# A graph attention stage: masked sums by source tile, three flat tiles beside the tables, stores on ScalarE, statistics in two parts

**Trace summary.** How to read it: one execution, slowest core, us unless ns; L and a number is a source line. 1 busy time by engine, 2 the same in 40 slices (tenths; PEclk the granted TensorE clock), 3 DMA queues, 4 the chain that set the end, 5 groups by cost and what they waited for, 6 DMA issues and landing times.

```text
span 995.3 us, 15827 instructions
## 1 busy us (share of the span) xinstructions
PE 913.5 (92%) x6293; PEld 528.0 (53%) x6294; DVE 587.8 (59%) x1185; ACT 387.4 (39%) x589; POOL 20.0 (2%) x51
## 2 busy tenths in 40 slices
PE   4779999999989999999999999998579998868998
PEld 3556554454445445544554455444268988844543
DVE  6995542256625587534354444784777499985522
ACT  7441421051104112434433433663166399735200
POOL 4000000000000000000000000110000000000000
PEclk9899999999999999999999999998989999979999
DMA  5131032201070223033212211000011011043011
GB/s 203 33 64 23 1 128 53 53 1 43 30 171 2 94 45 63 1 109 51 44 68 50 52 34 43 1 1 1 3 52 37 18 53 54 2 124 82 1 53 53
DMA packets 81442, 49.65 MB, mean 50 GB/s; under 512 B 74960, under 2 KB 74960, under 8 KB 79312
## 3 DMA queue, kind: packets, MB, share of 16 engines
q1 hardware_dynamic: 80208, 43.37, 17.1%
q10 hardware_dynamic: 1152, 5.12, 1.4%
HBM read 27.46 MB, written 2.66 MB: 30 GB/s over the span
## 4 chain that ended last, share of the span: by engine, by line
PE 71%; DVE 20%; ACT 6%; issue 2%; POOL 1%; DMA 0%; DVEq 0%; ACTq 0%
PE ps L1516 34%; PE ps L1412 29%; PE ps L1617 5%; DVE AH L872 3%; DVE AH L1180 2%; DVE HN L869 2%; DVE HT L1180 1%; PE ps L1633 1%; DVE WV L770 1%; PE ps L1384 1%; ACT HT L615 1%; DVE HN L1191 1%; DVE HN L1193 1%; DVE HN L1196 1%; DVE X L1199 1%
## 5 line engine op out<-in xcount | busy, mean ns | idle before, releaser
L1412 PE MATMUL ps<-AT,HN 125*128 125x417 bf16 (+1 forms) x1680 | 306.9, 344 | 17.8 <-DVE HN L1231 12.2
L1412 PEld LDWEIGHTS ps<-AT,HN 125*128 125x128 f16 (+1 forms) x1680 | 164.5, 99 | 157.1 <-DVE HN L1231 11.6
L1516 PE MATMUL ps<-WV,HT 128*128 128x512 f16 x840 | 192.8, 379 | 0.0
L1516 PE MATMUL ps<-WV,HN 128*128 128x512 f16 x840 | 192.8, 379 | 0.0
L1516 PEld LDWEIGHTS ps<-WV,HN 128*128 128x128 f16 x840 | 82.3, 98 | 99.0
L1516 PEld LDWEIGHTS ps<-WV,HT 128*128 128x128 f16 x840 | 81.8, 98 | 96.8
L578 ACT CAST HN<-WV 128x417 f16<-128x417 f32 (+1 forms) x84 | 45.2, 538 | 182.2 <-DVE WV L935 182.2
L770 DVE SCALAR_TENSOR_TENSOR WV<-ps,unscale,BB 125x512 f32<-125x512 f32 x70 | 52.5, 750 | 106.6 <-PE ps L1516 103.6
L943 DVE TENSOR_TENSOR HN<-WV,HN 128x417 f16<-128x417 f32 (+1 forms) x84 | 49.9, 594 | 70.5 <-ACT HN L578 70.5
L935 DVE TENSOR_TENSOR WV<-ps,INV 128x417 f32<-128x417 f32 (+1 forms) x84 | 49.4, 589 | 62.6 <-PE ps L1412 51.3
L1384 PE MATMUL ps<-AH,HN 128*128 128x260 bf16 (+22 forms) x468 | 49.6, 256 | 18.9 <-DVE AH L872 18.9
(11 more groups left out here) (232 smaller groups left out, 942.4 us busy)
## 6 DMA issues: line engine op xcount, KB each, us to landing
RW<-weights SPq DMA_DIRECT2D x16, 1024.0 KB, 6.2
HN<-score_rows ACTq DMA_DIRECT2D x8, 625.0 KB, 3.7
X<-x SPq DMA_DIRECT2D x5, 512.0 KB, 6.6
out<-X SPq DMA_DIRECT2D x10, 256.0 KB, 2.0
BB<-biases SPq DMA_DIRECT2D x7, 256.0 KB, 3.6
HT<-HN SPq DMA_TRANSPOSE x70, 3.1
WV<-edges SPq DMA_DIRECT2D x1, 313.0 KB, 3.0
iota<-biases SPq DMA_DIRECT2D x1, 256.0 KB, 7.9
```

The lines of the kernel that those rows point to most:

```text
L1412: ins = nc.tensor.matmul(agg[:, 0, 512 * i:512 * i + hi - lo], HP[0:P, k, w, bass.ds(128 * f, 128)], counts[0:P, k, lo:hi], start=(start a ...
L1516: ins = nc.tensor.matmul(out_ap, node_columns(s, w, k, m), weights16[s][:, v, k, :], start=(i == 0), stop=(i == len(pairs) - 1))
```

**Starting point.**

- time, median of 3 runs: 997.1 us (996.07 to 997.54)
- profiled execution: 997.43 us, span 995.3 us
- busy: PE, DVE, ACT over the span: 913.5 us (92%), 587.8 us (59%), 387.4 us (39%)
- mean granted TensorE clock: 0.978
- flat sums (L1617), idle of PE ahead of them: 11.4 us, ended by the tables of VectorE (L1105)
- 800 to 820 us: PE, DVE, ACT busy: 18.42, 18.90, 19.54 of 20 us
- 880 to 900 us: PE, DVE, ACT busy: 11.44, 18.29, 12.48 of 20 us, granted clock 0.66

**Computes.**

```python
h = jnp.maximum(_layernorm(x, axis=-1), 0.0)
x = x + _L2_gnn_ref(h, edge_index, L2_gnn_Ws, L2_gnn_Wb, L2_gnn_a_w, L2_gnn_a_b)
h = jnp.maximum(_layernorm(x, axis=-1), 0.0)
x = x + _L3_gnn_ref(h, src, dst, 0, L3_gnn_W_self, L3_gnn_W_neigh, L3_gnn_b)
...
# _L2_gnn_ref
for h in range(Ws.shape[0]):            # 8 heads, 512 -> 64
    Wx = x @ Ws[h] + Wb[h]
    d = Wx.shape[-1]
    s = Wx[v_tgt] @ a_w[h, :d] + Wx[v_src] @ a_w[h, d:] + a_b[h]
    s = jax.nn.leaky_relu(s, negative_slope=0.2)
    alpha = _segment_softmax(s, v_tgt, n)
    outs.append(jax.ops.segment_sum(alpha[:, None] * Wx[v_src], v_tgt, num_segments=n))
return jnp.stack(outs, axis=1).reshape(n, -1)
```

**Patch.** Flat sums of the first three target tiles go source by source, each as soon as that source's table is there; the other seven follow tile by tile, in banks given by a list, and ScalarE instead of VectorE stores them. The masks of head 0 begin during the tables. The masked sums of heads 0 to 6 have the source tile as the outer loop and the target tile as the inner one, and a mask buffer comes free source tile by source tile; head 7 keeps target tiles outside. The addition of a head comes behind a listed mask and takes both groups of banks in common operations where it can, and gives PSUM free before its last four operations. The statistics of the first 384 columns are taken ahead of head 6's addition or behind it, those of the last 128 in the tail; a factor is moved into the variance's operation.

```diff
+FIRST = 3
+FLAT_SLOT = [0, 1, 2, 3, 0, 2, 1, 0, 2, 3]
+FLAT_STORED = [max([j + 1 for j in range(t) if FLAT_SLOT[j] == FLAT_SLOT[t]], default=0) for t in range(T)]
+EARLY = (4, 6, 8)
+MASKS_AT = [1, 1, 1, 1, 2, 2, 2, 2, 2, 3]
+MASKS_BY = [len(EARLY) + sum(MASKS_AT[:i]) for i in range(T + 1)]
+POST_AFTER = [9, 8, 6, 5, 3, 2]
+SPLIT = 6 * DH
...
-            return ps[:, 2 * (t % 4):2 * (t % 4) + 2, 0:260]
+            return ps[:, 2 * FLAT_SLOT[t]:2 * FLAT_SLOT[t] + 2, 0:260]
...
                 act.wait_ge(s_rows[h % 2], 16 * (h // 2 + 1))
                 if h >= 2:
-                    act.wait_ge(s_unit, T * (h - 1))
+                    act.wait_ge(s_unit, T * (h - 2) + k + 1)
                 nc.scalar.activation(mask(h, k)[0:P, 0:N], rows[0:P, h % 2, :], ACT.Relu, bias=fac[0:P, 4, k, h:h + 1]).then_inc(s_r, 1)
 
+            def store_flat(t):
+
+                act.wait_ge(s_bt, t + 1)
+                nc.scalar.copy(WX[0:P, t, :, :].rearrange("p (b h) n -> p b (h n)", b=2), base_of(t)[0:P]).then_inc(s_be, 1)
+
             def attention():
-                act.wait_ge(s_wx, T)
                 load_rows(0)
                 load_rows(1)
+                j = 0
+                for i in range(T):
+                    table_high(i)
+                    if i in EARLY:
+                        act.wait_ge(s_wx, T)
+                        excess(0, j)
+                        j += 1
+                act.wait_ge(s_one, 1)
                 for i in range(T):
                     table_high(T + i)
-                    excess(2 * i // T, 2 * i % T)
-                    excess(2 * i // T, 2 * i % T + 1)
-                    if i in (HALF - 1, T - 1):
-                        load_rows(2 + i // HALF)
+                    for _ in range(MASKS_AT[i]):
+                        excess(j // T, j % T)
+                        j += 1
+                        if j % T == 0:
+                            load_rows(1 + j // T)
+                    if i > 0:
+                        store_flat(i - 1)
+                store_flat(T - 1)
                 for h in range(2, HEADS):
...
-            def add_head(h, group, fl):
-
-                q, nq, nr = group
-                a, b = 3 * q, 3 * q + nq * nr
-                sums = sums_of(h, q, nq, nr)
-                of = lambda ap: ap.rearrange("p (q r) n -> p q r n", r=nr)
-                sh = of(SH[0:P, a:b, :])
-                dve.wait_ge(s_unit, T * h + b)
-                fl(nc.vector.tensor_tensor(sh, of(WX[0:P, a:b, h, :]), sums[:, :, :, 1, :], ALU.subtract))
-                fl(nc.vector.tensor_tensor(SH[0:P, a:b, :], SH[0:P, a:b, :], fac[0:P, 3, a:b, h].unsqueeze(2).broadcast_to([P, b - a, 65]),
+            def add_head(h, groups, fl):
+                lo, hi = 3 * groups[0][0], 3 * groups[-1][0] + groups[-1][1] * groups[-1][2]
+                all_of = SH[0:P, lo:hi, :]
+                def regions(group):
+                    q, nq, nr = group
+                    a, b = 3 * q, 3 * q + nq * nr
+                    of = lambda ap: ap.rearrange("p (q r) n -> p q r n", r=nr)
+                    return of(SH[0:P, a:b, :]), of(WX[0:P, a:b, h, :]), sums_of(h, q, nq, nr), b - a
+                dve.wait_ge(s_unit, T * h + hi)
+                for group in groups:
+                    sh, wx, sums, _ = regions(group)
+                    ins = nc.vector.tensor_tensor(sh, wx, sums[:, :, :, 1, :], ALU.subtract)
+                fl(ins)
+                fl(nc.vector.tensor_tensor(all_of, all_of, fac[0:P, 3, lo:hi, h].unsqueeze(2).broadcast_to([P, hi - lo, 65]), ALU.mult))
+                for group in groups:
+                    sh, _, sums, n = regions(group)
+                    nc.vector.tensor_tensor(sh, sh, sums[:, :, :, 0, :], ALU.add).then_inc(s_post, n)
+                dve.wait_ge(s_post, T * h + hi)
+                fl(nc.vector.tensor_scalar(den[0:P, lo:hi], SH[0:P, lo:hi, DH], 1e-30, kinv[0:P, h:h + 1], ALU.max, ALU.mult))
+                fl(nc.vector.reciprocal(den[0:P, lo:hi], den[0:P, lo:hi]))
+                fl(nc.vector.tensor_tensor(SH[0:P, lo:hi, 0:DH], SH[0:P, lo:hi, 0:DH], den[0:P, lo:hi].unsqueeze(2).broadcast_to([P, hi - lo, DH]),
                                            ALU.mult))
-                fl(nc.vector.tensor_tensor(sh, sh, sums[:, :, :, 0, :], ALU.add))
-                fl(nc.vector.tensor_scalar(den[0:P, a:b], SH[0:P, a:b, DH], 1e-30, kinv[0:P, h:h + 1], ALU.max, ALU.mult))
-                fl(nc.vector.reciprocal(den[0:P, a:b], den[0:P, a:b]))
-                fl(nc.vector.tensor_tensor(SH[0:P, a:b, 0:DH], SH[0:P, a:b, 0:DH], den[0:P, a:b].unsqueeze(2).broadcast_to([P, b - a, DH]),
-                                           ALU.mult))
-                to = X[0:P, a:b, DH * h:DH * h + DH]
-                nc.vector.tensor_tensor(to, to, SH[0:P, a:b, 0:DH], ALU.add).then_inc(s_post, b - a)
-                dve.wait_ge(s_post, T * h + b)
+                to = X[0:P, lo:hi, DH * h:DH * h + DH]
+                fl(nc.vector.tensor_tensor(to, to, SH[0:P, lo:hi, 0:DH], ALU.add))
 
             def edge_weights_masked():
                 fl = Chain(dve, s_fin).link
                 dve.wait_ge(s_one, 1)
-                dve.wait_ge(s_tdw, 16)
                 weighted(T)
+                done = 0
                 for t in range(T):
                     if t + 1 < T:
                         weighted(T + t + 1)
                     dve.wait_ge(s_pr, T + t + 1)
                     table_low(T + t)
-                    masked_counts(2 * t)
-                    masked_counts(2 * t + 1)
-                    dve.wait_ge(s_bt, t + 1)
-                    nc.vector.tensor_copy(WX[0:P, t, :, :].rearrange("p (b h) n -> p b (h n)", b=2), base_of(t)[0:P]).then_inc(s_be, 1)
+                    while done < MASKS_BY[t]:
+                        masked_counts(done)
+                        done += 1
+                while done < 2 * T:
+                    masked_counts(done)
+                    done += 1
                 dve.wait_ge(s_be, T)
                 dve.wait_ge(s_tab, 2 * T)
-                for h in range(HEADS - 1):
-                    for group in ALL_BANKS:
-                        add_head(h, group, fl)
-                    if h + 2 < HEADS:
-                        for k in range(T):
-                            masked_counts(T * (h + 2) + k)
-                normalise_sums(lambda group: add_head(HEADS - 1, group, fl))
+                for h in range(HEADS - 2):
+                    for k in range(T):
+                        masked_counts(T * (h + 2) + k)
+                        if k == POST_AFTER[h]:
+                            add_head(h, ALL_BANKS, fl)
+                        if h + 3 == HEADS and k > 3:
+                            early_statistics(k - 4)
+                add_head(HEADS - 2, ALL_BANKS, fl)
+                for m in range(6, T):
+                    early_statistics(m)
+                normalise_sums(lambda group: add_head(HEADS - 1, [group], fl))
+            def early_statistics(m):
+                nc.vector.bn_stats(stats[0:P, m, 0, :], X[0:P, m, 0:SPLIT])
 
             def normalise_sums(finish):
 
                     a, b = 3 * q, 3 * q + nq * nr
                     finish(group)
                     for m in range(a, b):
-                        ins = nc.vector.bn_stats(stats[0:P, m, :], X[0:P, m, :])
+                        ins = nc.vector.bn_stats(stats[0:P, m, 1, :], X[0:P, m, SPLIT:D])
                     link(ins)
                     for m in range(a, b):
-                        ins = nc.vector.bn_aggr(moments[0:P, m, 0:2], stats[0:P, m, :])
+                        ins = nc.vector.bn_aggr(moments[0:P, m, 0:2], stats[0:P, m, :, :])
                     link(ins)
                     mean, var, root, q = (moments[0:P, a:b, i] for i in range(4))
-                    nc.vector.tensor_scalar(var, var, LN_EPS, None, ALU.add).then_inc(s_var, 1)
+                    nc.vector.tensor_scalar(var, var, LN_EPS, 0.25 / LN_SCALE ** 2, ALU.add, ALU.mult).then_inc(s_var, 1)
                     if g > 0:
                         low_parts(*BY_BANK[g - 1])
                     link(nc.vector.tensor_tensor(root, q, root, ALU.add))
-                    link(nc.vector.tensor_scalar(root, root, 0.5 / LN_SCALE, None, ALU.mult))
                     link(nc.vector.reciprocal(root, root))
                     nc.vector.scalar_tensor_tensor(out=q, in0=mean, scalar=-1.0, in1=root, op0=ALU.mult, op1=ALU.mult).then_inc(s_shift, b - a)
...
             def attend():
-                pe.wait_ge(s_tab, T)
-                pe.wait_ge(s_fac, 1)
+                def flat(t, k):
+                    for half in range(2):
+                        for w in range(2):
+                            ins = nc.tensor.matmul(base_of(t)[:, half].rearrange("p (h n) -> p h n", n=65),
+                                                   ATf[0:P, N * k + P * t:N * k + P * t + 128],
```

(72 more changed lines are left out.)

**Effect.** New time over old: 0.9742, so faster.

The kernel with the change took 971.12 us (median of four, 970.2 to 972.49) against 997.14 us (median of four): a ratio of 0.9742, 95% interval 0.9725 to 0.9759, 26 us faster. The profiled execution, the slowest of the four, took 972.49 us with a span of 970.4 us, 24.9 us less than before.

What follows compares the result with a forecast made beforehand. The prediction took TensorE to bound the attention stage first, then VectorE from head 2's masks on, with ScalarE just under it. Head 7 16.4 us earlier plus 4.5 us in the tail, about 21 us, gave 976 us, range 967 to 986.

Steps and rivals of the forecast that it cites:

- Three early flat tiles, 11 of at most 14 us kept, head 0 at 764 us: Attention stage: three flat tiles move beside table building, saving 11 of up to 14 us; head 0 starts near 764, not 775.
- Masks of head 2 start near 765 us instead of 788, sixty at 1.33 us end near 845, the counts near 850: Masked stage: tile-by-tile release starts ScalarE's masks at about 765 us; VectorE's counts end near 850 instead of 867.6.
- Additions near 5.1 us; VectorE the bound: Masked stage on VectorE, the bound at 13.5 us a head: merging operations shortens a head's addition from 6.2 to 5.1 us.
- Addition of head 6 and four early statistics, 5.1 + 2.5 us; first group of head 7 at 857.5 us, 16.4 us earlier: Behind the counts: these two take 5.1 + 2.5 us, so head 7's first group starts near 857.5 instead of 873.9.
- Tail shorter by 4.5 us: Tail, four groups: statistics cover 64 columns instead of 512, about 1.2 us less a group, one operation goes; some 4.5 us.
- The way to the other side: Masked heads: table gaps leave TensorE at the lower clock, eight heads give back 31 us, about 1007 us; chance slower 0.03.

**Why the prediction was right, and where its sum was off.**

The forecast was 976 us with a range of 967 to 986; measured were 971.12 us. The direction and the mechanism held: flat sums beside the tables, masks released sooner, shorter additions. The sum was 5 us short, for sizes that partly cancel, and one of its savings, the shorter tail, was none.

The main cause of the gain is that the engines of the attention stage hardly wait for one another any more. It has two halves, each shown on the chip. First, TensorE does three tiles of flat sums while the tables are built. With all flat sums begun only behind the last table, and nothing else put back, the kernel took 984.64 us, 13.5 us more than the changed kernel's 971.12. Second, the masked stage became shorter for VectorE, which bounds it: the masked sums by source tile let ScalarE start the masks of head 2 at 1.2 us behind the first masked sum instead of 11.7, and an addition of a head takes 4.94 us instead of 6.23 us. With the order by target tile, its release of masks and the additions ahead of the counts put back, the kernel took 979.3 us; with the additions in two groups put back, 980.75 us.

The two parts of the second half lean on one another. Taken singly they are worth 7.5 and 8.9 us between the first masked sum and the first group of head 7, 16.4 together; but the same stretch was 98.8 us before the change (775.11 to 873.87) and 85.8 us with the change but for the split statistics (760.07 to 845.85), 13.0 us. The old order with short additions is held by ScalarE at 12.85 us a head, where VectorE needed 13.5 us before; so in the old order short additions save some 0.65 us a head, and only the new order lets them save the whole 1.3 us. An estimate from the same traces says so too: with the order by target put back the stretch was 98.0 us, 93.3 without the 4.7 us of early statistics on its chain, so the shorter additions took 5.5 us off the 98.8 and the new order 7.5 more, 13.0 in all. That is a reading of the traces; a kernel with both put back and the early flat sums kept was not run.

Point by point:

- *Three early flat tiles, 11 of at most 14 us kept, head 0 at 764 us.* Too small: 13.7 us, head 0 at 761.4. On the chain the flat sums begin 11.1 us earlier, take 1.8 us less (45.58 against 47.40) and are followed by no wait of 0.8 us for a store. The delays for which the forecast kept 3 us back hardly came: the last flat table begins at 726.87 us against 726.18, of which 0.27 us had come in ahead of the stage (the exponent factors' input at 707.76 against 707.49). The ten stores by ScalarE, 0.58 us each, cost TensorE no wait in the flat sums; what that move alone is worth was not tried, nor the list of banks or the early masks of head 0. That TensorE also kept its clock was not in the sum. Granted were 1.00 from 720 to 730 us, against 0.51 before, where TensorE had sat idle for 11.4 us. The Trainium skill, "TensorE: Matmul & The Clock Gate", Part 1, says that the default is a throttled clock and that activity releases it; these rows agree.
- *Masks of head 2 start near 765 us instead of 788, sixty at 1.33 us end near 845, the counts near 850.* The start was 762.6, and that of before was 786.80, as 788.04 is only where the old chain takes the masks up; the masks ended at 838.7, and the last count with its statistics at 844.97. The term was mis-sized: 1.33 us is the duration of one mask by itself, while consecutive ones overlap, and sixty with the short stops between heads take 76.1 us (762.61 to 838.7), not 80. The spacing was there to be read: seven masks of head 2 stood on the old chain with 8.69 us, 1.24 us each. But the forecast went by the masks where VectorE sets the end of the counts. From 775.04 us, the last count of head 2, VectorE's chain has no gap: its fifty further counts, six additions and six early statistics last until 844.97, and the masks set only the first round of ten. VectorE's margin over ScalarE is small: with the statistics in one part the last mask ends at 837.4 us and the last count begins at 840.2.
- *Additions near 5.1 us; VectorE the bound.* They took 4.94 us, and that VectorE is the bound shows with the additions in two groups put back: the kernel took 9.6 us more while TensorE waited for VectorE. Five of the seven operations became one for both groups, and each saves a fixed cost: 65 elements took 227 ns, 585 took 770 ns, the merged 650 take 836 ns, 161 ns less than the two. The Trainium skill, "VectorE: DVE Perf Modes", section on the TRN2 errata, says that such an operation pays its latency once per instruction and gives (N+151)/0.96 ns for an fp32 tensor_tensor add; an estimate by it is 225, 767 and 834 ns, and the trace agrees.
- *Addition of head 6 and four early statistics, 5.1 + 2.5 us; first group of head 7 at 857.5 us, 16.4 us earlier.* They took 4.94 + 1.94 us, and the group came at 851.85, 22.0 us earlier: 13.7 from the flat sums and 8.3 from the masked stage.
- *Tail shorter by 4.5 us.* The tail, from the first group of head 7 to the last block, is shorter by 4.6 us (32.85 to 28.25), but this is no gain: the ten early statistics put 4.7 us on the same engine's chain ahead of it. With the statistics in one part the kernel took 969.51 us, no slower than with the split. The step that failed is to count the tail as a saving while only four of the ten early statistics were charged, 2.5 us; the other six went at nothing, and took 0.47 us each on the chain. The forecast also took 64 columns to be left for the tail, where the change leaves 128; its 1.2 us a group is still what three tiles saved (1.89 to 0.69 us), which is luck.
- *Not foreseen:* the 1.7 us given back in the last block, whose 60 matmuls behind the tail take 12.46 us instead of 10.78. From 882 to 884 us the granted clock is 0.50, with waits of 1.79, 1.97 and 1.34 us ahead of TensorE's last three bursts of matmuls; before the change the waits at that place were 0.69, 1.79 and 1.57 us and the clock was 1.00. What makes the difference the rows do not settle. The 60 matmuls take longer in the traces of all four experiments too: 12.46 us with the statistics in one part, 12.74 with the additions in two groups, 13.24 with all flat sums behind the tables and 13.55 with the order by target tile.
- *The way to the other side,* a lower clock through the masked stage: it did not happen, the granted clock is 1.00 in every stretch from 700 to 850 us.

The spans close: 13.7 + 8.3 + 4.6 - 1.7 = 24.9 us, the difference of the two profiled spans. The forecast missed 5.6 us of gain up to head 7, and the 1.7 us given back, which it did not foresee, hide part of that. Two more parts of the change were not tried by themselves: the PSUM banks freed before the last four operations of an addition, and the factor moved into the variance's operation.

**What to carry to other kernels.**

When three engines are each busy over 95% of a stage, find the one without a gap on the chain and price every part of a change on it: an operation merged there counts in full, and work moved from one place to another of the same chain saves nothing (here 4.6 us came off the tail and 4.7 us went on ahead of it). Where two measures loosen the same ring of waits, the losses found by putting back one at a time can add up to more than both bring together, since another engine takes over the pace when only one is made. For a run of equal instructions take the spacing of their starts, not the duration of one.

**What the runs showed of the hardware.**

- Consecutive masks on ScalarE start 1.24 us apart though each lasts 1.33 us, and counts on VectorE 0.72 to 0.73 us apart though each lasts 0.80 us: the end of one overlaps the start of the next.
- Statistics taken in two parts cost more in all: 551 ns for 384 columns and 283 ns for 128 against 684 ns for 512, 150 ns more a tile.
- The same upstream code put the first masked sum anywhere from 758.92 to 761.38 us in four runs with early flat sums, so distances within a stage tell more than absolute starts.
